# The first norm of a group between the second and third store of an older group's rows, on GpSimd

## The chip, the cores and the metric

The kernel runs on one core of one Trainium2 chip. The metric is the device time of one execution in microseconds, as the median of several runs. The core's engines each run their own list of instructions in order and meet through semaphores: TensorE (PE: matmuls; PEld: its weight loads), VectorE (DVE), ScalarE (ACT), GpSimd (POOL) and SyncE (SP, which here only issues loads).

## The reference, cut to what matters

The input `x` is 32 sequences of 256 steps by 128 channels. Three layers follow each other, and L = 250 of the 256 steps are left after the first.

- A convolution with 7 taps whose weights are made from the input: `w = tanh(einsum('blc,dck->bkdl', x[:, -L:, :], weights))`, and `h = sum over k of x shifted by k, times w_k`.
- A causal attention on `m = layernorm(h)` with keys, queries and values of 128 channels, the softmax taken over the queries (axis 1), and `h = h + m + read`.
- A mixture of eight experts on `xf = layernorm(h)`: the gate picks one expert per row by argmax, `y = relu(xf @ W1[e] + b1[e]) @ W2[e] + b2[e]`, and the output is `h + y`.

All in float32.

## The kernel before, in words

The 32 sequences are worked in 16 **groups** of two. Convolution, attention and the routing of a group are spread over five **steps**; in step t an engine works on group t (convolution), t-1, t-2, t-3 and t-4 (the latest stages) by turns. `run_part1` writes out 6 steps, runs 10 more as a loop of five turns of two steps each, and writes out the last four. Within a step the order of each engine's work is written out by hand in that engine's function `step`, and nothing else decides it. Every engine's list is followed strictly in order: an instruction that waits for a semaphore holds all behind it.

The stages that matter here, for a group g:

- DVE: `moments_h` (L807) makes mean and variance of `h`. POOL: `norm_h` (L496 to L501) turns them into shift and scale; this is the **first norm**. ACT: `normalize_h` (L620) writes `m`. DVE: `add_m` (L814) writes `hm = h + m`. PE: `turn_m` (L1135) transposes `m` and waits for `hm` first, since both use one bank.
- DVE: `add_read` (L847) adds the attention's result to `hm` and writes the group's rows into the tile `rows`, in SBUF, of which there are two buffers: group g uses the buffer of group g-2. Therefore it begins with `dve.wait_ge(routed_out[g.of(2)], g.uses(2, 16 * TILES))`: all four stores of group g-2 out of that buffer must have landed. In DVE's order `add_read` of one group stands directly ahead of `add_m` of the next.
- DVE: `place_rows` (L919) writes `row_at`, the place in the table `routed` in HBM of each row, expert by expert.
- POOL: `route` numbers the rows (L524, L528; the second waits for `row_at`) and then issues four indirect DMAs (L531), the **stores**, one per 125 rows. Each adds 16 to `routed_out` when it has landed.

POOL's list for a step is: first norm of group t-1, three sums of taps of group t (`sum_tap`, L516, 128 by 500 elements each), second norm of group t-2 (L496 to L501 on `rows`), `route` of group t-3 with its four stores. So the four stores of group t-3 stand directly ahead of the first norm of group t, which is the first work of the next step. Other queues see nothing of this order: SP loads `x`, and issues the loads of the expert phase once the stores of 13 groups have landed.

After the groups, 70 slots of 128 rows of one expert each go through the expert layers, and POOL stores their results (L558); the first 20 of them begin beside the last groups.

Of the kernel before, what the change touches and what calls it, by code (L numbers as in the profile page):

```python
# [54 lines left out]
def audio_tower(nc, x, tok_w, wk, bk, wq, bq, wv, bv, w1, b1, w2, b2, wg, bg, out):  # L55
# [8 lines left out]
    TILES = 2 * PER  # L64
# [3 lines left out]
    PADDING = E * REGION  # L68
# [19 lines left out]
    routed = nc.dram_tensor("routed", (PADDING + 128, ROW), FP32).ap()  # L88

    ctx = ExitStack()  # L90
    with ctx:
        def sb(name, shape, dt=FP32):
            return ctx.enter_context(nc.sbuf_tensor(name, shape, dt))
# [4 lines left out]
        def sem(name):  # L98
            return ctx.enter_context(nc.semaphore(name))
# [49 lines left out]
        rows = sb("rows", [128, 2, TILES, ROW])  # L149
# [12 lines left out]
        row_at = sb("row_at", [128, 2, TILES], UINT32)  # L162
# [107 lines left out]
        routed_out = [sem(f"routed_out{i}") for i in range(2)]  # L270
# [42 lines left out]
        def in_groups(s, lag):  # L313

            return s is None or lag <= s < GROUPS + lag
# [131 lines left out]
        def _(pool):  # L447
# [45 lines left out]
            def normal(mean, var, moments_ready, steps, rstd_ready, g):  # L493

                pool.wait_ge(moments_ready, g.count(1, 1))
                pool.tensor_tensor(var, var, eps_s[0:HALF, :], ALU.add).then_inc(steps, 1)  # L496
                pool.tensor_tensor(mean, zero_s[0:HALF, :], mean, ALU.subtract).then_inc(steps, 1)
                pool.wait_ge(steps, g.count(3, 1))
                pool.tensor_tensor(var, var, power_s[0:HALF, :], ALU.pow).then_inc(steps, 1)  # L499
                pool.wait_ge(steps, g.count(3, 3))  # L500
                pool.tensor_tensor(mean, mean, var, ALU.mult).then_inc(rstd_ready, 1)  # L501

            def norm_h(g):
                normal(norm1[0:HALF, g.of(2), :, 0], norm1[0:HALF, g.of(2), :, 1], moments1_ready, norm1_steps,
                       rstd1_ready, g)

            def norm_h2(g):
                normal(rows[0:HALF, g.of(2), :, SHIFT], rows[0:HALF, g.of(2), :, RSTD], moments2_ready, norm2_steps,
                       rstd2_ready, g)

            def sum_tap(g, k):

                pool.wait_ge(conv_mul, g.count(TAPS, k + 1))
                if k > 1:
                    pool.wait_ge(pool_sum, g.count(3, k - 1))
                pool.tensor_tensor(prod[:, g.of(2), 0], prod[:, g.of(2), 0], prod[:, g.of(2), k], ALU.add)\  # L516
                    .then_inc(pool_sum, 1)

            def route(g):
                if g.at_least(2):  # L520
                    pool.wait_ge(routed_out[g.of(2)], g.uses(2, 16 * TILES))
                if g.at_least(1):
                    pool.wait_ge(token_next, g.count(1))
                pool.tensor_tensor(rows[0:HALF, g.of(2), :, TOKEN].bitcast(UINT32), next_token[0:HALF, :],  # L524
                                   zero_u[0:HALF, :], ALU.add).then_inc(token_written, 1)
                pool.wait_ge(token_written, g.count(1, 1))
                pool.wait_ge(place_ready, g.count(1, 1))
                pool.tensor_tensor(next_token[:, :], next_token[:, :], group_step[:, :], ALU.add)\  # L528
                    .then_inc(token_next, 1)
                for j in range(TILES):  # L530
                    pool.indirect_dma_start(  # L531
                        out=routed, out_offset=bass.IndirectOffsetOnAxis(ap=row_at[:, g.of(2), j:j + 1], axis=0),
                        in_=rows[:, g.of(2), j, :], in_offset=None,
                        bounds_check=PADDING + 127, oob_is_err=False).then_inc(routed_out[g.of(2)], 16)

            def taken_slots():

                pool.wait_ge(table_ready, 1)

                pool.tensor_tensor(taken[:, 0:E], early_end[:, 1:], early_end[:, 0:E], ALU.subtract)\  # L540
                    .then_inc(taken_steps, 1)
                pool.wait_ge(taken_steps, 1)
                pool.tensor_tensor(taken_rows[:, :], taken[:, :], unit_s[:, :], ALU.mult).then_inc(taken_steps, 1)
                pool.wait_ge(taken_steps, 2)

                pool.tensor_tensor(skip_taken[:, :], taken_rows[:, 1:], taken_rows[:, 0:E], ALU.subtract)\
                    .then_inc(taken_steps, 1)
                pool.tensor_tensor(skipped[:, E:E + 1], skipped[:, E:E + 1], taken_rows[:, 0:1], ALU.add)\
                    .then_inc(taken_steps, 1)
                pool.wait_ge(taken_steps, 4)  # L550
                pool.tensor_tensor(late_skip[:, :], skip_taken[:, :], region_size[:, :], ALU.add)\
                    .then_inc(taken_steps, 1)
# [11 lines left out]
            slots_at, first_slots = slot_steps(step2)  # L564

            def step(t, s):
                if in_groups(s, 1):
                    norm_h(t + -1)
                if in_groups(s, 0):
                    sum_tap(t, 1)  # L570
                    sum_tap(t, 2)
                    sum_tap(t, 3)
                if s == 17:
                    taken_slots()
                    for point in range(4):
                        slots_at(point)
                if in_groups(s, 2):
                    norm_h2(t + -2)
                if s == 17:
                    slots_at(4)  # L580
                if s == 18:
                    for point in range(5, 8):
                        slots_at(point)
                if in_groups(s, 3):
                    route(t + -3)

            run_part1(pool, step)
            first_slots()

# [764 lines left out]
```

## Time and profile before

| what | value |
|---|---|
| median of the runs (3) | 386.75 us (386.64 to 390.39) |
| the profiled execution's own time | 386.64 us |
| its span, first to last instruction | 384.6 us |
| PE busy | 342.4 us (89%) |
| DVE busy | 282.2 us (73%) |
| ACT busy | 264.9 us (69%) |
| POOL busy | 255.7 us (66%) |
| mean granted TensorE clock | 0.975 |

The span is 2.0 us shorter than the time of the same execution; those 2.0 us lie outside the instructions. The group phase runs to about 256 us of the span, and the expert phase begins about there. The share of busy time is an average over both phases; what a change in the group phase is worth is read from the chain of waits and the timeline of that phase. Lines of the profile are lines of the kernel before.

### The profile page before, as it was taken

How to read it: one execution, taken by the hardware profiler on the slowest of the kernel's cores; microseconds unless marked ns; L12 is line 12 of the kernel's file. 1: busy time of each engine (PE TensorE's matmuls, PEld its weight loads, DVE VectorE, ACT ScalarE, POOL GpSimd, SP SyncE). 2: the span in 40 equal slices, each digit the busy share in tenths (PEclk: the TensorE clock that was granted, in tenths of full speed). 3: DMA queues.
4: the chain of work that ended last, by engine and by line, in shares of the span. 5: the costliest groups of instructions: out<-in, count | busy, mean ns of one | idle time of the engine just before them, and what ended most of it. 6: DMA issues, size and time to landing. Idle time of an engine off the chain costs nothing.

```text
span 384.6 us, 8056 instructions
## 1 busy us (share of the span) xinstructions
PE 342.4 (89%) x1921; PEld 243.9 (63%) x1921; DVE 282.2 (73%) x956; ACT 264.9 (69%) x727; POOL 255.7 (66%) x380
## 2 busy tenths in 40 slices
PE   7889989999998998998999999758787999999960
PEld 5336647565574664765657657455675799999950
DVE  0878897878887797888788888863755677777740
ACT  3667859777787885887878778657553577777730
POOL 3354365785866868668578586755477777777771
PEclk9999999999999999999999999988998999999995
DMA  7910000110100101011010000024023434333210
GB/s 188 369 44 3 28 29 27 28 50 14 50 27 28 46 29 34 27 34 48 20 34 27 7 20 27 0 68 103 12 65 108 123 99 108 93 104 103 75 40 0
DMA packets 28843, 22.51 MB, mean 59 GB/s; under 512 B 4499, under 2 KB 26390, under 8 KB 28688
## 3 DMA queue, kind: packets, MB, share of 16 engines
q1 hardware_dynamic: 24528, 13.90, 13.4%
q0 software_dynamic: 4288, 8.30, 6.6%
q8 instruction: 11, 0.18, 0.2%
q14 instruction: 16, 0.13, 0.1%
HBM read 13.29 MB, written 9.48 MB: 59 GB/s over the span
## 4 chain that ended last, share of the span: by engine, by line
PE 38%; issue 20%; DVE 16%; POOL 15%; ACT 6%; DMA 1%; DVEq 1%; POOLq 1%; ACTq 0%
POOL routed L531 8%; PE conv_bank L1121 5%; DVE prod L776 4%; PE conv_bank L1254 4%; PE conv_bank L1230 4%; POOL norm L499 3%; ACT m L620 3%; PE q_bank L1142 3%; DVE stats L853 3%; DVE hm L814 2%; PE conv_bank L1246 2%; PE conv_bank L1241 1%; PE h_bank L1230 1%; ACT conv_bank L612 1%; PE h_bank L1254 1%
## 5 line engine op out<-in xcount | busy, mean ns | idle before, releaser
L1121 PE MATMUL conv_bank<-xT,tokw 128*128 128x500 f32 x224 | 110.7, 593 | 6.9 <-DVE prod L776 5.9
L776 DVE TENSOR_TENSOR prod<-conv_bank,xT 128x500 f32<-128x500 f32 x112 | 73.7, 670 | 15.6 <-ACT conv_bank L612 14.1
L558 POOL DMA_INDIRECT out_dram<-done_rows,tl x70 | 68.2, 974 | 21.6 <-issue 14.3
L531 POOL DMA_INDIRECT routed<-rows,row_at x64 | 63.4, 991 | 23.7 <-issue 23.7
L612 ACT ACTIVATE conv_bank<-conv_bank 128x500 f32<-128x500 f32 x112 | 64.5, 576 | 13.0 <-PE conv_bank L1121 13.0
L516 POOL TENSOR_TENSOR prod<-prod 128x500 f32<-128x500 f32 x48 | 59.8, 1245 | 10.3 <-DVE prod L776 7.2
L1121 PEld LDWEIGHTS conv_bank<-xT,tokw 128*128 128x128 f32 x224 | 36.5, 190 | 28.4 <-issue 16.3
L985 DVE TENSOR_TENSOR res<-tl,b_s 128x128 f32<-128x128 f32 x70 | 20.4, 292 | 21.3 <-PE conv_bank L1230 10.2
L703 ACT ACTIVATE xs<-tl 128x128 f32<-128x128 f32 x70 | 33.9, 484 | 0.0
L620 ACT ACTIVATE m<-h_bank,norm 125x128 f32<-125x128 f32 x64 | 24.0, 456 | 12.9 <-POOL norm L501 12.9
L675 ACT ACTIVATE xf<-rows 125x128 f32<-125x128 f32 x64 | 26.2, 483 | 0.0
L638 ACT ACTIVATE qT<-q_bank,bq_s 128x500 f32<-128x500 f32 x16 | 10.8, 678 | 22.2 <-PE q_bank L1142 22.2
L1230 PE MATMUL conv_bank<-w_s,xsT 128*128 x66 | 22.0, 415 | 0.8 <-DVE table L961 0.5
L1198 PEld LDWEIGHTS turn_bank<-wg_s,xfT 128*125 128x125 f32 x128 | 15.2, 188 | 11.1 <-ACT xfT L683 11.0
L698 ACT ACTIVATE xsT<-conv_bank 128x128 f32<-128x128 f32 x33 | 9.1, 277 | 17.0 <-PE conv_bank L1241 16.9
L665 ACT ACTIVATE vs<-vb,rden 125x128 f32<-125x128 f32 x64 | 20.3, 391 | 0.7 <-DVE rden L840 0.6
L1254 PE MATMUL conv_bank<-w_s,hidT 128*128 x132 | 20.6, 279 | 0.0
L528 POOL TENSOR_TENSOR next_token<-next_token,group_step 128x4 uint32<-128x4 uint32 x16 | 3.2, 197 | 26.2 <-DVE row_at L919 25.9
L1135 PEld LDWEIGHTS h_bank<-ident,m 125*128 125x128 f32 x64 | 7.0, 145 | 20.5 <-DVE hm L814 20.3
L496 POOL TENSOR_TENSOR rows<-rows,eps_s 125x4 f32<-125x4 f32 x16 | 8.0, 503 | 16.9 <-DVE rows L858 16.8
L1142 PE MATMUL q_bank<-mT,wq_s 128*128 128x500 f32 x32 | 18.2, 651 | 0.9 <-ACT mT L630 0.9
L814 DVE TENSOR_TENSOR hm<-h_bank,m 125x512 f32<-125x512 f32 x16 | 11.0, 690 | 10.7 <-ACT m L620 10.7
(206 smaller groups left out, 869.8 us busy)
## 6 DMA issues: line engine op xcount, KB each, us to landing
tl<-routed SPq DMA_DIRECT2D x70, 65.5 KB, 1.9
x_in<-in_x_dram SPq DMA_DIRECT2D x16, 256.0 KB, 2.9
out_dram<-done_rows,tl POOLq DMA_INDIRECT x70, 2.3
w_s<-in_L_ffn_W_dram SPq DMA_DIRECT2D x1, 1024.0 KB, 5.8
w_s<-in_L_ffn_W_dram SPq DMA_DIRECT2D x2, 512.0 KB, 7.2
b_s<-in_L_ffn_b_dram SPq DMA_DIRECT2D x1, 1024.0 KB, 8.8
routed<-rows,row_at POOLq DMA_INDIRECT x64, 2.4
routed<-padding_rows SPq DMA_DIRECT2D x9, 65.5 KB
```

Of the source, the lines that this page charges most:

```text
L516: pool.tensor_tensor(prod[:, g.of(2), 0], prod[:, g.of(2), 0], prod[:, g.of(2), k], ALU.add)\
L531: pool.indirect_dma_start(out=routed, out_offset=bass.IndirectOffsetOnAxis(ap=row_at[:, g.of(2), j:j + 1], axis=0), in_=rows[:, g.of(2), j ...
L558: pool.indirect_dma_start(out=out_rows, out_offset=bass.IndirectOffsetOnAxis(ap=tl[:, j.of(RING), TOKEN:ROW].bitcast(UINT32), axis=0), in_ ...
L612: act.activation(bank, bank, ACT.Tanh).then_inc(conv_tanh, 1)
L620: ins = act.activation(m[0:HALF, g.of(2), j, :], tiles_of(h_bank)[:, j, :], ACT.Identity, bias=norm1[0:HALF, g.of(2), j, 0:1], scale=norm1 ...
L675: ins = act.activation(xf[0:HALF, g.of(2), j, :], rr[:, j, 0:D], ACT.Identity, bias=rr[:, j, SHIFT:SHIFT + 1], scale=rr[:, j, RSTD:RSTD + 1])
L703: act.activation(xs[:, j.of(2)], row[:, 0:D], ACT.Identity, bias=row[:, SHIFT:SHIFT + 1], scale=row[:, RSTD:RSTD + 1]).then_inc(xs_ready, 1)
L776: dve.tensor_tensor(prod[:, g.of(2), k].rearrange("p (b t) -> p b t", b=PER), w, xT[:, g.of(2), :, k:k + L], ALU.mult).then_inc(conv_mul, 1)
L1121: pe.matmul(conv_bank[n][:, 0:GT], tokw[:, k, :], xT[:, g.of(2), :, TAPS - 1:TX], start=True, stop=True).then_inc(conv_mm, 1)
L1142: pe.matmul(q_bank[:, 0:GT], wq_s[:, :], mT[:, g.of(2)].rearrange("p j t -> p (j t)"), start=True, stop=True).then_inc(q_mm, 1)
L1230: pe.matmul(slot_bank(j)[:, D:D + H], xsT[:, j.of(2)], w1_s[:, bass.ds(e, 1), :].rearrange("p a h -> p (a h)"), start=True, stop=True)\
L1254: ins = pe.matmul(slot_bank(j)[:, D + H:2 * D + H], hidT[:, j.of(2), n * 128:(n + 1) * 128], w2_s[:, bass.ds(e, 1), n, :].rearrange("p a d ...
```

## The change

On POOL, `route` is split: `number` keeps the numbering and the wait for `row_at` where they were, at the end of a step, and the four stores become `route(g, js)`, which issues those named. The next step begins with the first two stores, then the first norm, then the other two stores. The two files differ in nothing else; the lists of the other four engines are the same. After the change the lines behind the function are 6 to 8 higher.

```diff
-            def route(g):
+            def route(g, js):
+                for j in js:
+                    pool.indirect_dma_start(
+                        out=routed, out_offset=bass.IndirectOffsetOnAxis(ap=row_at[:, g.of(2), j:j + 1], axis=0),
+                        in_=rows[:, g.of(2), j, :], in_offset=None,
+                        bounds_check=PADDING + 127, oob_is_err=False).then_inc(routed_out[g.of(2)], 16)
+
+            def number(g):
                 if g.at_least(2):
                     pool.wait_ge(routed_out[g.of(2)], g.uses(2, 16 * TILES))
...
                 pool.tensor_tensor(next_token[:, :], next_token[:, :], group_step[:, :], ALU.add)\
                     .then_inc(token_next, 1)
-                for j in range(TILES):
-                    pool.indirect_dma_start(
...
             def step(t, s):
+                if in_groups(s, 4):
+                    route(t + -4, (0, 1))
                 if in_groups(s, 1):
                     norm_h(t + -1)
+                if in_groups(s, 4):
+                    route(t + -4, (2, 3))
                 if in_groups(s, 0):
                     sum_tap(t, 1)
...
                 if in_groups(s, 3):
-                    route(t + -3)
+                    number(t + -3)
```

On POOL, at the border between steps 3 and 4 (the first place where stores and a first norm meet; `norm` is the first norm's tile, `routed<-rows` are the stores, `prod` the sums of taps), the list before is:

```order
L528 TENSOR_TENSOR next_token<-next_token,group_step 128x4 [waits place_ready,token_written]
L531 DMA routed<-rows,row_at 65664x131 x4
L496 TENSOR_TENSOR norm<-norm,eps_s 125x4 [waits moments1_ready]
L497 TENSOR_TENSOR norm<-zero_s,norm 125x4
L499 TENSOR_TENSOR norm<-norm,power_s 125x4 [waits norm1_steps]
L501 TENSOR_TENSOR norm<-norm 125x4 [waits norm1_steps]
L516 TENSOR_TENSOR prod<-prod 128x500 [waits conv_mul]
```

and now:

```order
L535 TENSOR_TENSOR next_token<-next_token,group_step 128x4 [waits place_ready,token_written]
L521 DMA routed<-rows,row_at 65664x131 x2
L496 TENSOR_TENSOR norm<-norm,eps_s 125x4 [waits moments1_ready]
L497 TENSOR_TENSOR norm<-zero_s,norm 125x4
L499 TENSOR_TENSOR norm<-norm,power_s 125x4 [waits norm1_steps]
L501 TENSOR_TENSOR norm<-norm 125x4 [waits norm1_steps]
L521 DMA routed<-rows,row_at 65664x131 x2
L516 TENSOR_TENSOR prod<-prod 128x500 [waits conv_mul]
```

The four instructions of the first norm, with their wait for the moments, now stand ahead of two of the four stores; the sums of taps still stand behind all of them.

On DVE, which waits for those stores, the list of the loop's turn is the same before and after (line numbers of the kernel before; `rows<-read_bank,hm` is `add_read`, `hm<-h_bank,m` is `add_m`):

```order
L776 TENSOR_TENSOR prod<-conv_bank,xT 128x500 [waits conv_tanh] x2
L847 TENSOR_TENSOR rows<-read_bank,hm 125x4x128 [waits routed_out0,hm_ready,read_mm]
L814 TENSOR_TENSOR hm<-h_bank,m 125x512 [waits h2_ready,m_ready]
L853 BN_STATS stats<-rows 125x6 [waits h2_ready]
L853 BN_STATS stats<-rows 125x6 x3
L776 TENSOR_TENSOR prod<-conv_bank,xT 128x500 [waits conv_tanh,stats2_ready]
```

Nothing moved here; `add_read` waits for `routed_out`, the semaphore of the stores.

## Rows read from the trace of the kernel before

**Rows 1.** The profile's page: the chain that ended last, by line.
```profile
POOL routed L531 8%; PE conv_bank L1121 5%; DVE prod L776 4%; PE conv_bank L1254 4%; PE conv_bank L1230 4%; POOL norm L499 3%; ACT m L620 3%; PE q_bank L1142 3%; DVE stats L853 3%; DVE hm L814 2%; PE conv_bank L1246 2%; PE conv_bank L1241 1%; PE h_bank L1230 1%; ACT conv_bank L612 1%; PE h_bank L1254 1%
```

**Rows 2.** Timeline of POOL, one step of the loop (start us, duration us, ... [idle before, releaser]).
```profile
156.15 1.05 POOL L531 DMA_INDIRECT routed<-rows,row_at  x1 [0.56 <-issue]
157.50 0.97 POOL L531 DMA_INDIRECT routed<-rows,row_at  x1 [0.30 <-issue]
...
160.04 0.97 POOL L531 DMA_INDIRECT routed<-rows,row_at  x1 [0.30 <-issue]
161.03 0.22 POOL L496 TENSOR_TENSOR norm<-norm,eps_s 125x4 f32<-125x4 f32 x1
...
162.45 0.20 POOL L501 TENSOR_TENSOR norm<-norm 125x4 f32<-125x4 f32 x1
162.60 3.89 POOL L516 TENSOR_TENSOR prod<-prod 128x500 f32<-128x500 f32 x3
```

**Rows 3.** Timeline of DVE, the same step.
```profile
158.86 0.35 DVE L807 BATCH_NORM_AGGREGATE norm<-stats 125x2 f32<-125x6 f32 x4
...
162.83 0.68 DVE L847 TENSOR_TENSOR rows<-read_bank,hm 125x512 f32<-125x512 f32 x1
164.22 0.69 DVE L814 TENSOR_TENSOR hm<-h_bank,m 125x512 f32<-125x512 f32 x1 [0.71 <-ACT m L620]
...
166.69 0.65 DVE L781 TENSOR_TENSOR prod<-prod 128x500 f32<-128x500 f32 x1
```

**Rows 4.** Chain of waits, an earlier step (start us, us, what).
```profile
80.66 3.81 DMA routed<-rows,row_at
```

**Rows 5.** Timeline of DVE, that earlier step.
```profile
84.49 0.69 DVE L847 TENSOR_TENSOR rows<-read_bank,hm 125x512 f32<-125x512 f32 x1 [0.90 <-DMA routed<-rows,row_at]
85.10 0.68 DVE L814 TENSOR_TENSOR hm<-h_bank,m 125x512 f32<-125x512 f32 x1
```

**Rows 6.** The tile `routed`: its DMAs from issue to landing.
```profile
DMA to landing us min/median/max: 1.7/2.3/4.1
```

**Rows 7.** Timeline of DVE, the first and the last step concerned.
```profile
64.07 0.35 DVE L807 BATCH_NORM_AGGREGATE norm<-stats 125x2 f32<-125x6 f32 x4
...
69.77 0.69 DVE L814 TENSOR_TENSOR hm<-h_bank,m 125x512 f32<-125x512 f32 x1 [1.00 <-ACT m L620]
...
251.81 0.34 DVE L807 BATCH_NORM_AGGREGATE norm<-stats 125x2 f32<-125x6 f32 x4
...
256.45 0.69 DVE L814 TENSOR_TENSOR hm<-h_bank,m 125x512 f32<-125x512 f32 x1 [0.83 <-ACT m L620]
```

**Rows 8.** Timeline of PE, two successive steps of the loop.
```profile
148.71 0.65 PE L1135 MATMUL h_bank<-ident,m 125*128 125x125 f32 x4 [0.34 <-DVE hm L814]
150.29 1.11 PE L1121 MATMUL conv_bank<-xT,tokw 128*128 128x500 f32 x2 [0.94 <-DVE prod L776]
...
151.50 1.08 PE L1142 MATMUL q_bank<-mT,wq_s 128*128 128x500 f32 x2
...
164.97 0.65 PE L1135 MATMUL h_bank<-ident,m 125*128 125x125 f32 x4 [0.26 <-DVE hm L814]
```

**Rows 9.** Timeline of PE, the last group's step.
```profile
257.20 1.09 PE L1135 MATMUL h_bank<-ident,m 125*128 125x125 f32 x4 [2.31 <-DVE hm L814]
...
259.06 2.00 PE L1142 MATMUL q_bank<-mT,wq_s 128*128 128x500 f32 x2 [0.34 <-ACT mT L630]
```

**Rows 10.** Busy time by stretch (us of PE, PEld, DVE, ACT, POOL; granted clock, DMA share, GB/s).
```profile
147.00:152.00 5.00, 3.73 (x19) 1.95 (x18) 4.13 (x15) 2.99 (x7) 4.47 (x6) 1.00 0.18 52
256.50:256.75 0.25, 0.00 (x0) 0.00 (x0) 0.25 (x1) 0.00 (x0) 0.00 (x0) 0.50 0.40 92
263.25:263.50 0.25, 0.00 (x0) 0.00 (x0) 0.00 (x0) 0.25 (x2) 0.04 (x1) 0.90 0.20 46
```

**Rows 11.** Timeline of all engines, an early step.
```profile
21.87 4.01 POOL L516 TENSOR_TENSOR prod<-prod 128x500 f32<-128x500 f32 x3
...
24.80 1.62 DVE L781 TENSOR_TENSOR prod<-prod 128x500 f32<-128x500 f32 x1
```

More of the change, by code:

```diff
@@ L529, in route @@
                     .then_inc(token_next, 1)
-                for j in range(TILES):
-                    pool.indirect_dma_start(
-                        out=routed, out_offset=bass.IndirectOffsetOnAxis(ap=row_at[:, g.of(2), j:j + 1], axis=0),
-                        in_=rows[:, g.of(2), j, :], in_offset=None,
-                        bounds_check=PADDING + 127, oob_is_err=False).then_inc(routed_out[g.of(2)], 16)
             def taken_slots():
```

## The prediction, made before the changed kernel ran

> **What bounds the kernel now.** I read the page's chain first. By line, its largest entry is the stores on POOL (L531), and the first norm (L499), `m` on ACT (L620) and `hm` on DVE (L814) are on it too [rows 1]. So in the group phase the chain runs: `row_at` on DVE, four stores on POOL, first norm, `m`, `hm`, DVE's and PE's work to the next `row_at`.
>
> Then the timeline of POOL in one step of the loop [rows 2]. The stores start at 156.15 and 157.50, the fourth at 160.04; the norm starts at 161.03, at once behind the fourth, and ends at 162.65. Its input has been ready for long: the moments end on DVE at 158.86 + 0.35 = 159.21 [rows 3]. So the norm stands 1.8 us behind its data, only because of the queue.
>
> Then DVE in the same step [rows 3]. `hm` starts at 164.22 after 0.71 us of waiting for `m`. Directly ahead of it stands `add_read` (162.83, no idle time noted). By the code it needs all four stores of group g-2 to have landed, out of the same buffer. A store that starts at 160.04 and lands after the median 2.3 us [rows 6] has landed at 162.34, 0.49 us before `add_read`. So this wait is hidden now, but barely. Once it shows: the chain of an earlier step contains the fourth store, 80.66 + 3.81 = 84.47 [rows 4], and `add_read` starts at 84.49 after 0.90 us on just that DMA, with `hm` 0.61 us later and no longer waiting for `m` [rows 5].
>
> **The change, part by part.** The norm moves ahead of two stores, and two stores move behind the norm with its wait. No instruction is added or removed on any engine. The norm meets stores in 13 steps (first norms of groups 3 to 15; stores of groups 0 to 12).
>
> *What it gives.* The norm no longer waits for stores three and four. Store two ends at 158.47, the moments at 159.21, so the norm starts at about 159.3 (0.1 us for the signal, my allowance): 1.7 us earlier. Of that, `hm` can use 0.71 us at most, since `add_read` stands ahead of it on DVE and the 0.71 us is all its idle time there.
>
> *What it costs.* Stores three and four start behind the norm. From the end of the moments: 0.1 to the norm's start; 1.62 for the norm (161.03 to 162.65); 0.56 to the next store (the gap that the trace shows between a compute instruction and a first store, against 0.30 between two stores); 1.35 from that start to the start of the fourth (157.50 - 156.15), all [rows 2]; 2.3 to its landing [rows 6]; 0.02 to `add_read` and 0.61 on to `hm` [rows 4, 5]. The sum is 6.56 us, so `hm` starts at 159.21 + 6.56 = 165.77 in place of 164.22: **1.55 us later**. The landing, not `m`, ends the wait of DVE.
>
> *What is queued behind that.* Everything behind `add_read` on DVE goes with it, first `hm`; PE waits for `hm` in `turn_m` [rows 8], and PE's convolution, queries and scores stand behind that. The idle time of PE ahead of `turn_m` shows that PE cannot swallow it: PE is already waiting there (0.34 and 0.26 us), so each further microsecond goes straight into the step. In the step with 0.94 us of idle time ahead of the convolution, the release is DVE's product that stands behind `hm`, so it goes along too. Thus `row_at`, the next stores and the next moments all move by the same 1.55 us, and it adds up from step to step.
>
> *The sums of taps.* They follow the fourth store: it would start at 162.84 and end at 163.81, the sums run from 163.8 to 167.7. DVE's own sum of two SBUF tiles (L781) stands 2.47 us behind `hm` [rows 3], so at 168.24. No overlap; I cost it at nothing. If it did overlap, the price is known: 1.62 us in place of 0.65 where POOL's sums ran from 21.87 to 25.88 [rows 3, 11].
>
> *The steps at the ends.* First: moments end at 64.42, `hm` was at 69.77, now 70.98: 1.21. Last: moments end at 252.15, `hm` was at 256.45, now 258.71: 2.26 [rows 7]. The eleven between: 11 x 1.55 = 17.05. Sum: **20.5 us**. Bounds: with the least landing of 1.7 us and the smaller gap of 0.30, each step costs 0.86 less, 9.3 in all; with the slow landing of 3.8 us [rows 4] in every step, 1.5 more, 40.
>
> *TensorE's clock.* Now PE waits longer in each step. In steps like the one at 164.97 its idle time ahead of `turn_m` becomes 0.26 + 1.55 = 1.81 us; in the others 0.34 + 1.55 = 1.89, then 0.65 of work, then 0.94 idle again [rows 8]. At present, 0.34 and 0.94 around that work leave the clock at 1.00, 2.4 GHz [rows 10]. But ahead of the last group, 2.31 us of idle time on PE, up to 257.20, saw it fall to 0.50, 1.2 GHz, by 256.50, and it came back only at about 263.3 [rows 9, 10]. The new idle times lie on both sides of that: 1.81 below, 1.89 + 0.94 in sum above. I take the clock to fall in about 6 of the 13 steps: most of the five with two idle stretches and one or two of the rest. One fall makes the queries' product take 2.00 us in place of 1.08 [rows 8, 9]; the convolution ahead of it has the same shape, so two such products on the path lose 2 x 0.92 = 1.8 us. At the least one product (0.9); at the most half of the 6.8 us at half clock (3.4). Six falls at 1.8: **10.8 us**.
>
> The Trainium skill says in "TensorE: Matmul & The Clock Gate", section "HAM oscillation", that a wait that returns with every tile can put the clock down in every single tile. By it all 13 steps would pay, 13 x 1.8 = 23.4 in place of 10.8. The trace has one such fall in the group phase, at its end, and is neutral on the rest.
>
> **The sum.** 386.64 us, the profiled execution's own time (2.0 us of it outside the span, 0.1 below the median of the runs), + 20.5 + 10.8 = **418 us**. Nothing in the expert phase gives it back: its loads wait for the stores of the 13th group, and its end for the last group.
>
> **The rivals.**
>
> 1. *The clock stays up.* For it: 1.81 us is under 2.31. Against: the sum of the two stretches is above. 386.64 + 20.5 = 407. Chance 0.18.
> 2. *The clock falls in all 13 steps.* 407 + 23.4 = 431; with the longer fall, more. Chance 0.14.
> 3. *Faster: the landing does not hold `add_read`.* This needs the semaphore's count to be reached by stores of older groups. Then `hm` gains 0.71 us where PE has the idle time to follow (0.34 + 0.94: five steps) and about 0.26 in the other eight: 5.6 us, so 381. It decides if the fourth store can land by 162.83, but it would only start at 162.84. Against it also [rows 4, 5], where DVE did wait for that DMA. Chance 0.03. Beside it: "SBUF — State Buffer", section "SBUF: two separate sides", of the Trainium skill, has GpSimd and a two-input DVE instruction exclude each other for a whole instruction. In this rival `hm` starts at 163.5 and L781 at about 166.0, inside the sums of 163.8 to 167.7, so up to 0.97 us a step [rows 3, 11] would be lost again and little of the gain be left.
> 4. *The store counts as done when POOL's instruction ends* (0.97 in place of 2.3). Then each step costs 1.55 - 1.33 = 0.22, in all 3 us: 390, no clear change. Against it: 3.81 us in [rows 4]. Chance 0.03.
>
> **How the numbers follow.** The forecast (the fourth store's landing is the new wait, and the clock falls in some of the steps) has 0.62, and its own range is 409 (two falls at 0.9) to 428 (some ten falls). The range of 80% reaches to rival 1 and the lower bound of its landing, and up to near rival 2: 404 to 430. 1% of this kernel is 3.9 us, about what a measurement can tell from no change. Faster by over 1%: rival 3, 0.03. Within 1%: rival 4, 0.03. Slower: 0.94.
>
> **What would show it.** The waits of the changed kernel: "DVE rows <- DMA routed" in 13 steps with 2 to 2.5 us each, where before it was once 0.90; "DVE hm <- ACT m" gone in the loop. POOL: the norm 0.1 us behind the moments, about 0.7 us idle ahead of it, the third store 0.56 us behind the norm. The distance from the end of the moments to `hm` 6.5 us in place of 5.0. Stretches of a granted clock of 0.50 in the group phase if it falls. If `hm` follows `add_read` at once but earlier than 164.2 relative to the moments at 159.2, the landing is not the wait and the forecast is wrong in its main term. If the clock is 1.00 all through, 10.8 us fall away.

## The result, and the profile after

The changed kernel takes **424.11 us** (median of 4 runs, 419.23 to 427.48), the kernel before 386.69 beside it. The ratio is 1.087, with a 95% interval of 1.077 to 1.098: slower, by 37 us in the medians and by some 34 by the ratio. The ratio leaves out the two longest of the four runs, whose mean granted clock was lower (0.926 and 0.918, against 0.949 and 0.933). The profiled execution took 419.23 us with a span of 417.1, against 386.64 and 384.6 before. So 32.6 us are to be found in it. Line numbers have moved: `add_read` is now L853, `hm` L820, the moments L813, the stores L521.

The list of waits of the changed kernel (engine, line, what it waited for: us in total, times, longest) names the cause in its third row:

```profile
ACT mT L636 <- PE h_bank L1141: 45.3, 16, 5.2
PEld h_bank L1141 <- DVE hm L820: 44.5, 16, 4.8
DVE rows L853 <- DMA routed<-rows,row_at: 35.2, 13, 4.0
PE h_bank L1141 <- DVE hm L820: 32.7, 15, 4.6
POOL norm L496 <- DVE norm L813: 28.9, 16, 7.6
```

VectorE waits for the landing of the stores in all 13 steps in which the norm meets them, 2.7 us on the mean. Before, it did so once, for 0.90 us [rows 5]. TensorE's `turn_m` and ScalarE's `mT` wait for what stands behind it. One step of the loop on GpSimd, to be laid beside [rows 2] (start us, duration us, ..., [idle before, releaser]):

```profile
172.49 0.97 POOL L521 DMA_INDIRECT routed<-rows,row_at  x1 [0.31 <-issue]
173.88 0.20 POOL L496 TENSOR_TENSOR norm<-norm,eps_s 125x4 f32<-125x4 f32 x1 [0.42 <-DVE norm L813]
...
175.30 0.20 POOL L501 TENSOR_TENSOR norm<-norm 125x4 f32<-125x4 f32 x1
176.04 1.04 POOL L521 DMA_INDIRECT routed<-rows,row_at  x1 [0.54 <-issue]
177.39 0.97 POOL L521 DMA_INDIRECT routed<-rows,row_at  x1 [0.30 <-issue]
178.37 3.91 POOL L516 TENSOR_TENSOR prod<-prod 128x500 f32<-128x500 f32 x3
```

And on VectorE, to be laid beside [rows 3]:

```profile
173.44 0.35 DVE L813 BATCH_NORM_AGGREGATE norm<-stats 125x2 f32<-125x6 f32 x4
...
180.20 0.69 DVE L853 TENSOR_TENSOR rows<-read_bank,hm 125x512 f32<-125x512 f32 x1 [2.76 <-DMA routed<-rows,row_at]
180.81 0.68 DVE L820 TENSOR_TENSOR hm<-h_bank,m 125x512 f32<-125x512 f32 x1
...
183.28 0.65 DVE L787 TENSOR_TENSOR prod<-prod 128x500 f32<-128x500 f32 x1
```

The norm has what it was moved for: it starts 0.09 us behind the moments (173.88 against 173.44 + 0.35), where it stood 1.8 us behind them. It is of no use. The fourth store now starts at 177.39, `add_read` waits for its landing until 180.20, and `hm` follows at once. From the end of the moments to `hm` it is 7.02 us here, against 5.01 in [rows 3].

TensorE shows the price, to be laid beside [rows 8]:

```profile
163.29 0.65 PE L1141 MATMUL h_bank<-ident,m 125*128 125x125 f32 x4 [2.13 <-DVE hm L820]
164.87 1.11 PE L1127 MATMUL conv_bank<-xT,tokw 128*128 128x500 f32 x2 [0.94 <-DVE prod L782]
...
181.55 0.65 PE L1141 MATMUL h_bank<-ident,m 125*128 125x125 f32 x4 [2.26 <-DVE hm L820]
```

It stands still for 2.13 and 2.26 us where it was 0.34 and 0.26. And some of these gaps bring its clock down. Busy time by stretch (us, PE, PEld, DVE, ACT, POOL, granted clock, DMA share, GB/s):

```profile
90.00:94.00 4.00, 3.31 (x9) 1.84 (x10) 3.04 (x11) 1.01 (x2) 2.05 (x5) 0.63 0.00 0
110.00:114.00 4.00, 3.76 (x14) 2.25 (x15) 3.85 (x16) 1.07 (x2) 1.79 (x4) 0.69 0.01 2
200.00:204.00 4.00, 3.76 (x9) 1.98 (x10) 2.58 (x11) 0.56 (x2) 2.05 (x5) 0.57 0.00 0
284.00:292.00 8.00, 5.41 (x14) 2.84 (x14) 3.26 (x15) 2.27 (x5) 3.91 (x8) 0.50 0.39 93
```

That is three falls in the loop, and one at the last group that lasts from 282 to 295 us where it lasted from 256 to 263 before [rows 10]. One more, in the expert phase, lasts from 323 to 334 us where it lasted from 294 to 298. These are counts of the profiled execution, whose mean clock was 0.949.

**Where the 32.6 us are.** I read the distance from the end of the moments to `hm` in each of the 13 steps of both traces. It grew by 24.4 us in all. The remaining 8.2 us come in two parts. Up to the last of these `hm` the time grew by 4.3 us more than these distances explain. The stretch from the last `hm` to the end of the span went from 128.2 to 132.0 us, 3.9. The first part has the three falls in it, the second the two longer falls.

The 24.4 us are not evenly spread. The first eight steps grew by 1.98 us each, the last five by 1.55 (four of them) and 2.30 (the last one). In the eight, `add_read` starts 2.27 to 4.01 us behind the fourth store's start; the worst is this row:

```profile
108.89 0.69 DVE L853 TENSOR_TENSOR rows<-read_bank,hm 125x512 f32<-125x512 f32 x1 [3.97 <-DMA routed<-rows,row_at]
```

In the last five it is 2.28 to 2.48 us. SP's load of the next x, 256 KB, is issued some 1.2 us behind the fourth store (at 106.10, the store at 104.88) in the first nine steps, and the last four have none. So it is a candidate for the spread, but the ninth step has it too and grew by 1.49 us only.

### The profile page after: what moved, and what is told of

It is laid out like the page before. It is cut to its first block and busy times, and to the rows that moved or that the text cites. A ratio compares the mean times of both kernels' runs of the same rounds, so it can differ in the third digit from the quotient of the medians.

```text
span 417.1 us, 8061 instructions
## 1 busy us (share of the span) xinstructions
PE 351.0 (84%) x1921; PEld 249.2 (60%) x1921; DVE 281.8 (68%) x956; ACT 265.3 (64%) x727; POOL 257.3 (62%) x380
## 5 line engine op out<-in xcount | busy, mean ns | idle before, releaser
L1127 PE MATMUL conv_bank<-xT,tokw 128*128 128x500 f32 x224 | 112.3, 600 | 6.9 <-DVE prod L782 5.9
L521 POOL DMA_INDIRECT routed<-rows,row_at x64 | 64.3, 1005 | 28.6 <-issue 28.6
L1127 PEld LDWEIGHTS conv_bank<-xT,tokw 128*128 128x128 f32 x224 | 36.8, 192 | 28.5 <-issue 16.3
L1141 PE MATMUL h_bank<-ident,m 125*128 125x125 f32 x64 | 10.7, 292 | 32.7 <-DVE hm L820 32.7
L636 ACT ACTIVATE mT<-h_bank 128x500 f32<-128x500 f32 x16 | 9.4, 587 | 45.3 <-PE h_bank L1141 45.3
L853 DVE TENSOR_TENSOR rows<-read_bank,hm 125x512 f32<-125x512 f32 x16 | 11.1, 692 | 36.1 <-DMA routed<-rows,row_at 35.2
L644 ACT ACTIVATE qT<-q_bank,bq_s 128x500 f32<-128x500 f32 x16 | 10.8, 678 | 26.7 <-PE q_bank L1148 26.7
L1204 PEld LDWEIGHTS turn_bank<-wg_s,xfT 128*125 128x125 f32 x128 | 15.2, 188 | 10.9 <-ACT xfT L689 10.8
L1148 PE MATMUL q_bank<-mT,wq_s 128*128 128x500 f32 x32 | 20.6, 730 | 0.9 <-ACT mT L636 0.9
```

What stands on the lines that cost most here:

```text
L521: pool.indirect_dma_start(out=routed, out_offset=bass.IndirectOffsetOnAxis(ap=row_at[:, g.of(2), j:j + 1], axis=0), in_=rows[:, g.of(2), j ...
L1127: pe.matmul(conv_bank[n][:, 0:GT], tokw[:, k, :], xT[:, g.of(2), :, TAPS - 1:TX], start=True, stop=True).then_inc(conv_mm, 1)
L1148: pe.matmul(q_bank[:, 0:GT], wq_s[:, :], mT[:, g.of(2)].rearrange("p j t -> p (j t)"), start=True, stop=True).then_inc(q_mm, 1)
```

## The experiments

Theory L, the **landing**: `hm` stands behind `add_read` on VectorE, and that waits for the last store of an older group out of the same buffer. So each store moved behind the norm lengthens the way to `hm`. The x load may make some landings longer, and TensorE's gaps bring its clock down on top. Rivals: that the split itself or GpSimd's own work sets the pace, and that the clock is the main loss.

### Four buffers: the wait gone, the order kept

`rows` and `row_at` get four buffers in place of two. So `add_read` waits for the stores of group g-4, which landed long ago. For this the loop's turn is four steps in place of two. The old order in the same form is the control.

```
+    RB = 4
-        rows = sb("rows", [128, 2, TILES, ROW])
+        rows = sb("rows", [128, RB, TILES, ROW])
...
-        PEELED = 6
+        PEELED = 8
...
-                if g.at_least(2):
-                    dve.wait_ge(routed_out[g.of(2)], g.uses(2, 16 * TILES))
+                if g.at_least(RB):
+                    dve.wait_ge(routed_out[g.of(RB)], g.uses(RB, 16 * TILES))
```

> The changed kernel with four buffers for the rows and their places in place of two (and loop turns of four steps), so that add_read waits for the stores of group g-4. Theory (landing): what costs is that add_read on DVE waits for the landing of the stores behind the norm; with older stores to wait for, the wait 'DVE rows <- DMA routed' is gone, the norm is still early, and the time is 380 to 388 us. Rival (pace): GpSimd's own list has become longer (the wait for the moments between stores, one more gap, sums of taps later), and that carries the time: then the buffers change nothing and it stays at 410 us or more.

> The kernel before with the same four buffers and loop turns of four steps: the control for the run above. Landing theory: only the one wait of 0.90 us goes, so 384 to 388 us. If buffers or turns of four steps cost or gain something by themselves (code, memory clearing), this run shows it and the run above is read against this one.

New order: **389.12 us**, ratio 1.003 (0.9997 to 1.0069). Old order: 394.36 us, 1.013 (1.005 to 1.021). The new order loses nothing that can be told apart once the wait is gone; its distance from the moments to `hm` is 4.17 us in most steps, below the 5.0 of before. GpSimd's work is the same as in the changed kernel, so neither the split nor GpSimd's pace made the 34 us. The control shows a cost of the form itself that I had not foreseen, some 5 us by the ratio. Its trace has one step of 19.4 us between neighbours of 15.1 to 16.3. It is the first step of the loop's second turn, and VectorE's first two instructions there, ScalarE's `vs` and TensorE's weight load for `read` behind them read:

```profile
174.70 0.69 DVE L822 TENSOR_TENSOR vb<-read_bank,bv_s 125x512 f32<-125x512 f32 x1 [2.44 <-issue]
177.30 0.18 DVE L841 RECIPROCAL rden<-den 125x4 f32<-125x4 f32 x1 [1.91 <-issue]
177.51 1.28 ACT L666 ACTIVATE vs<-vb,rden 125x128 f32<-125x128 f32 x4 [4.28 <-DVE rden L841]
178.90 0.49 PEld L1182 LDWEIGHTS read_bank<-vs,probs 125*125 125x125 f32 x2 [4.39 <-issue]
```

VectorE stands still for 2.44 and 1.91 us in which it waited for nothing that the profile shows. TensorE's 4.39 us follow from it: the row says "issue", but by the code `read` waits for `vs`, which waits for `rden`. The new order in this form has the same gaps on VectorE, 2.37 and 1.70 us, ahead of the same lines of code.

### Three stores, the norm, one store

```
-                    route(t + -4, (0, 1))
+                    route(t + -4, (0, 1, 2))
...
-                    route(t + -4, (2, 3))
+                    route(t + -4, (3,))
```

> The changed kernel with three stores ahead of the first norm and one behind. Landing theory: the norm starts behind the third store at about 159.8 on the scale of the step before, the fourth store at 161.9 in place of 160.0, landed at 164.2, hm at 164.9 in place of 164.2: 0.65 us a step, 13 steps, 8.5 us; TensorE's added idle time is under 1 us, so no falls of the clock in the loop: 393 to 398 us. Pace rival: one more gap of 0.26 us a step and the rest hidden: 388 to 391 us.

**405.98 us**, ratio 1.042 (1.032 to 1.052): about half the loss, but some 10 us above what was expected. The wait and two stretches of the clock:

```profile
DVE rows L853 <- DMA routed<-rows,row_at: 20.4, 13, 2.2
...
156.00:160.00 4.00, 4.00 (x11) 1.98 (x10) 2.01 (x6) 0.78 (x2) 2.29 (x5) 0.57 0.00 0
...
190.00:194.00 4.00, 3.96 (x10) 2.08 (x11) 2.38 (x10) 0.53 (x2) 2.56 (x5) 0.58 0.00 0
```

The distances from moments to `hm` sum to 9.7 us more than before, near what I had worked out. The profiled span, 404.1, is 19.5 us longer. The clock falls in five steps, every second one from 122 to 258 us. The first four of these take 18.5 to 19.0 us; steps of the same kind ahead of them, with the clock up, take 15.8 and 17.1 in turn. I had sized the landing well and left the falls out.

### All four stores behind the norm

```
-                if in_groups(s, 4):
-                    route(t + -4, (0, 1))
...
-                    route(t + -4, (2, 3))
+                    route(t + -4, (0, 1, 2, 3))
```

> The changed kernel with the norm ahead of all four stores instead of between the second and the third; nothing is left out. Landing theory (hm stands behind add_read, which waits for the fourth store's landing, so that each store moved behind the norm puts its own 1.27 to 1.35 us on the way from the moments to hm): two more stores are 2.6 us a step more than in the change, hm about 9.1 to 9.6 us behind the moments, 13 steps of it 34 us, so 424 + 34 = 458 us, 448 to 470 with more or fewer falls of TensorE's clock in the now longer gaps. Rival, that the loss is a toll for splitting the row of stores, or comes from GpSimd's total work, which is the same in both: 424 us, 418 to 430.

**471.25 us**, ratio 1.216 (1.209 to 1.224), 1 us above the upper end that I had given. The wait, and two of the steps' stretches:

```profile
DVE rows L851 <- DMA routed<-rows,row_at: 65.9, 13, 6.1
...
94.00:98.00 4.00, 2.88 (x6) 1.44 (x7) 3.57 (x12) 1.07 (x2) 3.26 (x5) 0.51 0.00 0
...
138.00:142.00 4.00, 3.14 (x9) 1.66 (x10) 3.22 (x12) 1.07 (x2) 2.95 (x5) 0.55 0.00 0
```

From moments to `hm` it is 9.05 to 9.63 us, as worked out, and 55.1 us more than before in all. The span is 83.3 us longer. The rest, 28.2 us, goes with a clock that now falls in all 13 steps. So the loss follows the number of stores behind the norm: 0, 1, 2 and 4 of them give 0, 9.7, 24.4 and 55.1 us in the distances. The toll for a split, the same whatever stands behind it, falls.

### The clock held up by filler

Fourteen transposes of the identity on TensorE ahead of `turn_m`, where it stands still. They take 1.69 us.

```
+            def fill(g):
+                bank_free([(probs_ready[0], -1), (q_ready, -1)], g)
+                for _ in range(14):
+                    pe.transpose(q_bank[:, 0:128], ident[:, :], ident[:, :])
...
+                    fill(t + -2)
                     turn_m(t + -2)
```

> The changed kernel with 14 transposes of the identity on TensorE (about 1.5 us, into the bank that the queries write next) ahead of turn_m in each step, whose result nobody reads. They fill idle time of about 2.1 us. Theory (landing first, clock second): the granted clock stays 1.00 in the group phase, what is left is the landing's part: before + 24 us from the distances from moments to hm in the trace, + about 2 us in the first three steps that have no idle time to fill: 409 to 415 us, and runs that differ little from each other. Rival (clock first): the falls of the clock are most of the loss, then under 402 us. Rival (no clock): the fills only cost, 424 us or more.

**413.41 us**, ratio 1.066 (1.058 to 1.075). The wait stays, the clock in the loop does not fall:

```profile
DVE rows L853 <- DMA routed<-rows,row_at: 32.3, 13, 3.8
...
110.00:114.00 4.00, 4.00 (x16) 2.27 (x15) 3.86 (x12) 3.40 (x8) 2.05 (x6) 1.00 0.00 0
200.00:204.00 4.00, 4.00 (x30) 3.46 (x29) 3.64 (x13) 3.91 (x15) 2.16 (x3) 1.00 0.05 16
282.00:286.00 4.00, 3.35 (x9) 1.60 (x8) 0.00 (x0) 2.92 (x7) 2.72 (x6) 0.50 0.46 113
```

By the ratios 8 us of the loss go with the filler (1.087 - 1.066, of 387), by the ends of the two intervals between 1 and 15; by the medians it is 10.7. Not all of that is the clock. The two profiled executions differ by 7.5 us (411.78 and 419.23), of which 2.9 are shorter landings: the distances from moments to `hm` sum to 21.4 us more than before in place of 24.4. Against that the filler costs 1.5 us in the first three steps, where TensorE had no idle time to fill. So the clock's part is about 6 us. The landing is the larger part and the clock the smaller one. At the last group (282 us) the clock falls as it did.

### A later x load

SP's load waits for the next group's first product instead of the turn of x, which puts it behind `hm`.

```
-                sp.wait_ge(x_turned, g.count(1, -1))
+                sp.wait_ge(conv_mul, g.count(TAPS, 1 - 2 * TAPS))
```

> The changed kernel, with one wait of SP altered: the next group's 256 KB x load no longer starts when the last turn of x is done (which is 1.2 us after the fourth store's start, beside that store's landing) but when the group's first product of the convolution is done, which is behind hm. Nothing is left out. Theory that the x load lengthens the landing: in the profiled run of the change add_read started 2.85 us (mean of 8) behind the fourth store's start while x loads were running and 2.35 us (mean of 5) once the last one was in; then the first eight steps come down to 2.35 as well, VectorE's waits for the stores from 35.2 us to about 31, and the time to 418 to 421 us. Rival, that the spread of the landing (2.3 to 4.0 us) has another source, since the kernel with filler transposes has the x load at the same distance from its store and lands in 2.3 to 2.7 us: the times stay where the change has them, 419 to 427 us, and the landings keep their spread.

**419.90 us** (416.65 to 422.67), ratio 1.084 (1.075 to 1.092). The time can't tell it from the change, since the intervals overlap. In the trace the wait of 31.3 us is the 31 of the theory, and the step that had waited 3.97 us has this:

```profile
DVE rows L853 <- DMA routed<-rows,row_at: 31.3, 13, 3.5
...
107.86 0.69 DVE L853 TENSOR_TENSOR rows<-read_bank,hm 125x512 f32<-125x512 f32 x1 [2.57 <-DMA routed<-rows,row_at]
```

`add_read` now starts 2.30 to 2.62 us behind the fourth store's start in all 13 steps, and the distances from moments to `hm` sum to 20.7 us more than before in place of 24.4. That agrees with an x load that lengthens the landing, but does not show it. With the filler, the x load stood at the same 1.2 us behind its store, and the landings were 2.27 to 2.69 us. And a slow one comes with no x load near: in the old order with all steps written out (two buffers, a control further below) a fourth store starts at 238.71 us, 42 us behind the last x load, and `add_read` waits for the stores until 242.82:

```profile
242.82 0.69 DVE L844 TENSOR_TENSOR rows<-read_bank,hm 125x512 f32<-125x512 f32 x1 [1.28 <-DMA routed<-rows,row_at]
```

The store of 3.81 us in [rows 4] had no x load behind it either; the next one was issued at 84.65, after it had landed. What stretches a landing stays open.

### Both cures together

The later x load and the filler, each as above.

> The changed kernel with both cures together: the later x load, which took the spread from the landings (2.33 to 2.62 us), and 14 identity transposes on TensorE ahead of the turn of m, which kept its clock up in the loop. Nothing is left out. If the loss of the change is the landing at 2.35 us (1.55 us a step, 20.5 us in all, as forecast), the x loads' lengthening of it, the falls of the clock in the loop and a longer tail, then what is left here is 20.5 us and the tail of up to 4: 387 + 20.5 = 407.5 to 412 us, below the 413.4 of the filler alone. Rival, that late x loads only shift the stall to a later turn of x or that the filler's gain was chance: 413 to 420 us.

**408.31 us**, ratio 1.052 (1.046 to 1.058), below the filler alone (1.058 to 1.075, the intervals only touch). What is left of the loss is 0.052 x 387.3 = 20 us. The distances in its trace sum to 21.0 us more than before, about the landing at its plain length in 13 steps. But with the filler alone they summed to 21.4, so the landings do not explain why this run is faster than that one; that stays open.

### Why four buffers did not win: the loop's jump

All 16 steps are written out, with no loop:

```
-        PEELED = 8
+        PEELED = GROUPS
-            loops = (GROUPS - PEELED) // 4
-            with eng.Fori(0, loops) as i:
-                for c in range(4):
-                    step(Turn(i, 4, PEELED + c), None)
+            loops = 0
```

> The changed order with 4 buffers of the rows, as in the kernel that came to 389.12 us, but without the group loop: all 16 steps are written out one behind the other. Nothing is left out. Theory that the two kernels with turns of four steps lose some 4 us at the loop's jump back (in each trace one step of 19.4 us, between neighbours of 15.2 to 16.3, with TensorE idle for 3.5 or 4.4 us, named issue, ahead of read_bank, and a fall of its clock at that place): without the jump the step is 15.7 us like its neighbours, 389.1 - 3.7 = 385.4, and a little less if the fall of the clock goes too: 383 to 386 us, which would be faster than the kernel before. Rival, that the four buffers or the longer program cost it anyway: 388 to 390 us, or over 391 if written-out code stalls at more places.

> The kernel before with the group loop's turns all written out one behind the other (no loop, 2 buffers as before); nothing is left out. Theory that only the backward jump of the long turn (four steps) stalls: the short turn of two steps shows no such gap in the trace of before, so nothing changes, 385.5 to 388.5 us. Rival, that written-out code comes in too slowly: idle time named issue of over 1 us at several places on TensorE, and 390 us or more.

> The old order (four stores in a row, norm behind them) with 4 buffers of the rows and all steps written out: the control for the new order in the same form, which came to 385.84 us (ratio 0.9953). Nothing is left out. Theory that the new order itself gains where add_read need not wait: its steps took 15.46 us on the mean (15.25 and 15.69 in turn), those of the old order 15.68 to 15.7, so 13 steps x 0.23 = 3 us more here, 387 to 390 us. Rival, that the gain comes from writing the steps out (the old order with 2 buffers, written out, came to 386.76): 385 to 386.5 us.

New order, four buffers: **385.84 us**, ratio 0.995 (0.992 to 0.9985), faster than before by half a per cent. Old order, two buffers: 386.76, ratio 0.997 (0.993 to 1.001). Old order, four buffers: 386.69, ratio 0.998 (0.9955 to 1.0011). The step of 19.4 us is gone in both forms with four buffers. So it was the jump back of the long turn, not the buffers. In the lists of DMA queues the long turn (first row, the old order with four buffers) had more packets of instructions than the kernel before (second row: packets, MB, share). The written-out forms, which have no such gap, have 25 or 26, so the count goes with the amount of code and does not show the stall:

```profile
q14 instruction: 27, 0.22, 0.2%
```

```profile
q14 instruction: 16, 0.13, 0.1%
```

The Trainium skill says in "Runtime: NRT & Kernel Launch", section "Instruction fetch mechanics", that a taken branch to code outside the pages at hand has to wait for that page. The trace agrees: VectorE stood still for 4.35 us in all behind the jump of four steps, with no such gap in the loop of two and none where no jump is.

Against its control the new order is only 0.85 us ahead, less than can be told apart. Its steps gain little: 15.47 us on the mean against 15.69 (from the `hm` of group 4 to that of group 14), though `hm` comes 0.9 us sooner behind the moments. Two stretches of the new order (four buffers, written out), first VectorE, then GpSimd:

```profile
159.93 0.68 DVE L851 TENSOR_TENSOR rows<-read_bank,hm 125x512 f32<-125x512 f32 x1
160.53 0.67 DVE L818 TENSOR_TENSOR hm<-h_bank,m 125x512 f32<-125x512 f32 x1
...
162.90 1.25 DVE L785 TENSOR_TENSOR prod<-prod 128x500 f32<-128x500 f32 x1
```

```profile
159.97 0.98 POOL L519 DMA_INDIRECT routed<-rows,row_at  x1 [0.31 <-issue]
160.94 4.32 POOL L514 TENSOR_TENSOR prod<-prod 128x500 f32<-128x500 f32 x3
165.22 0.64 POOL L494 TENSOR_TENSOR rows<-rows,eps_s 125x4 f32<-125x4 f32 x1
```

`hm` and what follows it come earlier, and so VectorE's own sum of two tiles in SBUF (L785) falls into GpSimd's sums (160.94 to 165.26). It takes 1.25 us in place of 0.65, and GpSimd's sums 4.32 in place of 3.89. Over all groups, the groups of instructions of the new and then of the old order in this form (busy us, mean ns of one | idle before):

```profile
L785 DVE TENSOR_TENSOR prod<-prod 128x500 f32<-128x500 f32 x16 | 19.5, 1219 | 0.1
```

```profile
L779 DVE TENSOR_TENSOR prod<-prod 128x500 f32<-128x500 f32 x16 | 12.2, 762 | 0.1
```

This is what the section "SBUF: two separate sides" of "SBUF — State Buffer" in the Trainium skill states, and what the third rival of the prediction had priced with it: up to 0.97 us a step given back. Here it is 0.60 us on VectorE and 0.43 on GpSimd in the step shown. That this is why the steps gain only 0.2 us is argued; no run takes the overlap away.

### Filler at the last group, for both orders

The new order's loop was 2.7 us shorter, but the stretch from its last `hm` to the end took 131.4 us against 128.5. TensorE's clock differs there. The stretches from 250 to 266 us, first of the new order, then of the old one (both four buffers, written out):

```profile
250.00:258.00 8.00, 6.28 (x25) 4.15 (x25) 4.02 (x19) 2.65 (x7) 5.19 (x11) 0.55 0.15 41
258.00:266.00 8.00, 7.13 (x29) 5.50 (x29) 2.18 (x7) 5.80 (x18) 3.95 (x9) 0.59 0.55 121
```

```profile
250.00:258.00 8.00, 4.05 (x30) 3.53 (x31) 5.31 (x27) 4.39 (x13) 4.08 (x9) 0.97 0.26 65
258.00:266.00 8.00, 6.96 (x33) 4.25 (x31) 2.08 (x6) 5.68 (x19) 5.99 (x13) 0.82 0.54 129
```

So 36 transposes of the identity were put into the gaps of the last two steps, at five places like this one (one of them behind an added wait for `conv_mul`):

```
+                if s == 17:
+                    fill(11)
                 if in_groups(s, 2):
                     turn_m(t + -2)
```

> The new order with 4 buffers and all steps written out (385.84 us), with 36 identity transposes on TensorE in the gaps of the last group's two steps, so that it does not stand still there. Nothing is left out. In that kernel's trace the clock is at 0.50 from 250.7 to 264.5 us, and the stretch from the last hm to the end is 131.4 us, against 128.5 in the old order in the same form, whose clock falls there for some 4 us only; its steps had taken 0.20 us less each (15.46 against 15.66). Theory that the new order's gain in the loop is given back by this fall: with the clock held the end comes 2.5 to 5 us earlier, 381 to 383.5 us. Rival, that the end is set by transfers and other engines there, whatever the clock: 385 to 387 us. If the filler is in the way of the gate, read or turn of the last group: over 387.

> The old order in the same form (4 buffers, written out, 386.69 us) with the same 36 transposes in the last group's gaps: the control. Nothing is left out. If the filler only holds the clock, it has less to give here, where the fall lasted some 4 us (q and k of the last group at 1.90 and 1.87 us instead of 1.08 and 1.00): 1 to 2.5 us, 384 to 386 us, and the new order then stands 2 to 3 us ahead of the old one. Rival, that the two orders are worth the same in this form: both within 1 us of each other.

New order: **384.99 us**, ratio 0.9965 (0.993 to 0.9996). Old order: **384.74 us**, ratio 0.996 (0.993 to 0.999). The clock stays at 1.00 from 250 to 266 us in both. The gain was smaller than I had expected for the new order, and the two are equal, as the rival said. In the profiled executions the new order meets another fall in the expert phase, the old one does not (same stretch, new order first):

```profile
288.00:298.00 10.00, 7.63 (x31) 6.27 (x31) 4.49 (x20) 2.79 (x9) 7.53 (x10) 0.54 0.49 130
```

```profile
288.00:298.00 10.00, 6.78 (x45) 4.94 (x44) 6.65 (x31) 3.86 (x13) 7.38 (x10) 1.00 0.49 124
```

That may be where the loop's 2.7 us went this time, but no run here held the clock there. It stays open. What can be said: three of the written-out forms are about half a per cent faster than the kernel before, and the old order is among them, so the new order is not needed for it.

## Why the prediction was right, and where it was off

The forecast was 418 us with a range of 404 to 430, and slower with 0.94. It came to 424.11. Its mechanism held. Point by point:

- **The landing as the new wait.** Held: 13 waits of VectorE for the stores, 2.2 to 4.0 us each, `hm` no longer waiting for `m` in the loop, and the loss gone when the wait was taken away by buffers (389.12). The fourth rival (a store counts as done with GpSimd's instruction) falls, since `add_read` starts 2.3 us or more behind the store's start, not 0.97. The third rival (faster) falls in these two buffers by the same row.
- **Its size, 1.55 us a step.** Right to 0.01 us at the end: four of the last five steps grew by 1.55 on the mean, and the last by 2.30 (forecast 2.26). Under-sized in the first eight, 1.98 each. The step that failed is the term "2.3 to its landing": I took the median over all stores (1.7 to 4.1 us), and in these eight steps it came to 2.85 us on the mean and 4.01 once. The sum of the landing's part was 20.5; it measured 24.4, and 20.7 with the x load moved. That the x load stretches it is not shown.
- **GpSimd's timing.** The norm stands 0.09 us behind the moments (0.1), the third store 0.54 behind the norm (0.56), the fourth 1.35 behind the third. The idle time ahead of the norm is 0.42 us, not 0.7 (by the prediction's own rows, 158.47 to 159.3, it would be 0.8). It costs nothing.
- **The sums of taps.** Held: no overlap in the loop, L787 takes 0.65 us in the step shown.
- **TensorE's clock, six falls at 1.8 us.** The size of one was about right: in the change, the step with the fall at 200 us took 19.4 us. The one two steps earlier, of the same kind and without a fall, took 18.3, of which 0.5 was a longer landing, so 1.6 us for the fall. With all four stores behind the norm, 28.2 us over 13 steps are 2.2 each, with the kernel's end in it. The number was wrong: three in the loop of the profiled execution, of which two are in steps with two idle stretches, and one is in the step that waited 3.97 us. The other executions had a lower mean clock and may have had more. The step behind the number failed too: idle times of 2.13 and 0.94 us (at 163.29) left the clock up here, though in sum they are above the 2.31 that stood for a fall, while with one store behind the norm 0.96 and 0.94 us (at 154.09 and 155.67 us) brought it down. So the length of the idle time did not decide it from one kernel to the next. The upper end of the forecast's own range, 428 for "some ten falls", was also too high by its own price: ten falls at 1.8 give 425. Instead the end costs 3.9 us, a term that the sum did not have. So this part came to 8.2 us where 10.8 were forecast, by other items. By the filler the clock's part was about 6 us.
- **Rivals 1 and 2.** The clock up, 407: not in the change; 408.31 once it was held and the x load moved. The rule of "HAM oscillation" in "TensorE: Matmul & The Clock Gate" of the Trainium skill, by which each step would pay: three of 13 here, so no; 13 of 13 with all four stores behind the norm, so there it held.

The two misses have opposite signs: +3.9 in the landing, -2.6 in the clock. The forecast stands 1.2 us from the profiled execution's 419.23. That nearness is luck of the sum. The median stands 6 us above it, 386.69 times the ratio (420.4) 2.4 us, and the four runs spread over 8 us, which the trace of one execution can't explain.

## What to carry to other kernels

Before an instruction is moved ahead of stores, look at what stands in line behind those stores' completion, not only at what the instruction itself releases: here the freed 1.7 us could be used for 0.71 at most, and the fourth store's landing, hidden by 0.49 us, became the wait of every step. Count the wait by the slow landings too, not by the median alone, and add what the longer gaps do to TensorE's clock, also at the end of the phase. If a buffer's reuse is that wait, more buffers remove it, but watch the length of the loop's turn that they ask for.

## What the runs showed of the hardware that I had not expected

- More idle time did not always mean more falls of the clock, counted in one execution of each kernel. With one store behind the norm VectorE's waits were 1.3 to 2.2 us and the clock fell five times; with two, at 2.2 to 4.0 us, three times; with four, at 4.8 to 6.1 us, 13 times.
- The landing of an indirect store, by the wait of `add_read`, took 2.3 to 4.0 us in one execution with a 256 KB load issued 1.2 us behind the store, and 2.27 to 2.69 us in another at the same distance. It took 4.1 us in a third, 42 us behind the last such load.
- Behind the jump back of a loop turn of four steps VectorE stood still for 4.1 and 4.4 us (2.37 + 1.70 and 2.44 + 1.91), ahead of its first two instructions. TensorE's own gap there was a wait for that. The turn of two showed no such gap.
